# A transformer block on one core: a third x buffer, statistics and normalisations moved to other stages and engines

### What does this kernel compute?

```python
def ln(x): return (x - mean(x)) / sqrt(var(x) + 1e-5)
def binarize(w): return mean(abs(w), axis=1, keepdims=True) * sign(w)
def attn(x):
    Q, K, V = x @ Wq.T + bq, x @ Wk.T + bk, x @ Wv.T + bv
    scores = einsum('bqd,bkd->bqk', Q, K) / sqrt(256)
    p = softmax(scores * gaussian_mask(1024), axis=-1)
    return einsum('bqk,bkd->bqd', p, V) @ Wo.T + bo
def ffn(x):
    h = gelu(x @ binarize(w1).T + b1)     # exact gelu
    return h @ binarize(w2).T + b2
x = x + attn(ln(x))
x = x + ffn(ln(x))
```

### What does the change do?

x lies in three buffers instead of two. The statistics of the batch after next (xin, bn_stats and bn_aggr) move from the attention stage to VectorE's `head`, among the FFN rows; GpSimd makes their reciprocal deviations there. The loads and stores of x are issued behind the last regrouping of a batch, in the projections. ScalarE normalises the next batch's x around the first exponentials of a batch, and, with a bias that GpSimd computes (nmr2), x for the FFN too, which VectorE did; in the last batch VectorE still does it. TensorE turns the next batch's rows directly behind the last scores, ahead of the weighing of tile 4. The keys are split in two places; x2l is laid out by halves, the first hidden column is ordered by halves and starts in other PSUM banks; values and their copies are grouped 3 and 1 instead of 2 and 2. Context lines and declarations are cut.

```diff
-                sp.dma_start(xin[1][:, n * TH:(n + 1) * TH, :],
-                             x_v[1, :, n * TH:(n + 1) * TH, :]).then_inc(x_loaded[1][n], 16)
+            for s in range(1, X_SLOTS):
+                for n in range(N2):
+                    sp.dma_start(xin[s][:, n * TH:(n + 1) * TH, :],
+                                 x_v[s, :, n * TH:(n + 1) * TH, :]).then_inc(x_loaded[s][n], 16)
...
@@ -243,40 +246,38 @@
...
-            def store(b, s, n, done):
-
-                sp.wait_ge(y_set, T * b + TH * done)
-                sp.dma_start(out_v[b, :, n * TH:(n + 1) * TH, :],
-                             xin[s][:, n * TH:(n + 1) * TH, :]).then_inc(y_stored[n], 16)
-
-            def load(b, s, n):
-
-                sp.wait_ge(y_stored[n], 16 * (b + 1))
+            def store(b, n, tiles, done):
+                sp.wait_ge(y_set, T * b + done)
+                sp.dma_start(out_v[b, :, tiles, :], xin[b % X_SLOTS][:, tiles, :]).then_inc(y_stored[n], 16)
+
+            def load(b, n):
+                s = b % X_SLOTS
+                sp.wait_ge(y_stored[n], 16 * (b - X_SLOTS + 1))
                 sp.dma_start(xin[s][:, n * TH:(n + 1) * TH, :],
-                             x_v[b + 2, :, n * TH:(n + 1) * TH, :]).then_inc(x_loaded[s][n], 16)
-
-            def batch(b, s, more, load_more):
+                             x_v[b, :, n * TH:(n + 1) * TH, :]).then_inc(x_loaded[s][n], 16)
+
+            def batch(b, more):
...
+                if b > 0:
+                    for n in range(N2):
+                        store(b - 1, n, slice(n * TH, (n + 1) * TH), T)
+                    if b + 2 < B:
+                        for n in range(N2):
+                            load(b + 2, n)
                 if more:
-                    for q in range(TH - 1):
+                    for q in range(TH):
                         regroup_probs(b + 1, q)
-                first = 1 if more else 0
-                store(b, s, first, 1)
-                if load_more:
-                    load(b, s, first)
-                store(b, s, 1 - first, 2)
-                if load_more:
-                    load(b, s, 1 - first)
-                if more:
-                    regroup_probs(b + 1, TH - 1)
...
             for b in range(B):
-                batch(b, b % 2, b < B - 1, b < B - 2)
-            for n in range(N2):
-                sp.wait_ge(y_stored[n], 16 * B)
+                batch(b, b < B - 1)
+            store(B - 1, 0, slice(0, TH), TH)
+            store(B - 1, 1, slice(TH, T - 1), T - 1)
+            store(B - 1, 1, slice(T - 1, T), T)
+            sp.wait_ge(y_stored[0], 16 * B)
+            sp.wait_ge(y_stored[1], 16 * (B + 1))
...
@@ -301,9 +302,12 @@
...
-
-            def split_keys(b):
-                for n in range(N2):
+                pool.wait_ge(rstd2_set, T * b + q + 1)
+                pool.tensor_scalar(nmr2[:, q:q + 1], mv2[:, q, 0:1], rstd2[:, q:q + 1], -1.0,
+                                   ALU.mult, ALU.mult).then_inc(nmr2_set, 1)
+
+            def split_keys(b, halves):
+                for n in halves:
                     pool.wait_ge(kh_set, N2 * b + n + 1)
...
@@ -333,41 +337,42 @@
...
-            split_keys(0)
+            split_keys(0, range(N2))
...
-            for q in range(TH - 1):
-                lo_probs(0, q)
+            lo_probs(0, 0)
+            rstd_attention(1)
+            lo_probs(0, 1)
+            lo_probs(0, 2)
...
-                rstd_ffn(b, 1)
-                lo_probs(b, 3)
-                rstd_ffn(b, 2)
-                lo_probs(b, 4)
-                if more:
-                    rstd_attention(b + 1)
-                rstd_ffn(b, 3)
-                lo_probs(b, 5)
+                for q in range(1, TH):
+                    lo_probs(b, q + 2)
+                    rstd_ffn(b, q)
+                lo_probs(b, 6)
                 rstd_ffn(b, 4)
-                lo_probs(b, 6)
...
+                if more:
+                    split_keys(b + 1, range(0, 1))
...
-                    split_keys(b + 1)
+                    split_keys(b + 1, range(1, 2))
...
-                        add_bias(b + 1, 1 - s, r)
+                        add_bias(b + 1, (b + 1) % X_SLOTS, r)
+                        if r == 6 and b + 2 < B:
+                            rstd_attention(b + 2)
...
             for b in range(B):
-                batch(b, b % 2, b < B - 1)
+                batch(b, b % X_SLOTS, b < B - 1)
         @block.scalar
...
@@ -496,35 +501,52 @@
...
+            def normalize_ffn(b, s, q):
+                act.wait_ge(nmr2_set, T * b + q + 1)
+                act.activation(xn2[:, q, :], xin[s][:, q, :], ACT.Identity, bias=nmr2[:, q:q + 1],
+                               scale=rstd2[:, q:q + 1]).then_inc(xn2_set, 1)
+
             def batch(b, s, more):
+                if more:
+                    normalize_attention(b + 1, (b + 1) % X_SLOTS, range(TH))
...
+                if more:
+                    normalize_attention(b + 1, (b + 1) % X_SLOTS, range(TH, T))
+                    normalize_ffn(b, s, 0)
...
+                if more:
+                    normalize_ffn(b, s, 1)
...
-                if more:
-                    normalize_attention(b + 1, 1 - s, range(TH))
-                exponentials(b, 7)
                 if not more:
+                    exponentials(b, 7)
...
-                normalize_attention(b + 1, 1 - s, range(TH, T))
+                normalize_ffn(b, s, 2)
+                hi_rows(b + 1, 0)
+                exponentials(b, 7)
                 hi_probs(b, 6)
-                hi_rows(b + 1, 0)
+                normalize_ffn(b, s, 3)
                 hi_rows(b + 1, 1)
+                hi_keys(b + 1, range(0, 1))
                 hi_probs(b, 7)
+                normalize_ffn(b, s, 4)
                 hi_queries(b + 1, range(0, 2))
-                hi_keys(b + 1, range(N2))
+                hi_keys(b + 1, range(1, 2))
+                normalize_ffn(b, s, 5)
                 hi_queries(b + 1, range(2, QG))
+                normalize_ffn(b, s, 6)
                 hi_rows_ffn(b, 0, slot(0))
-                hi_values(b + 1, range(0, 2))
+                normalize_ffn(b, s, 7)
+                hi_values(b + 1, range(0, 3))
                 hi_rows_ffn(b, 1, slot(1))
-                hi_values(b + 1, range(2, VG))
+                hi_values(b + 1, range(3, VG))
...
-                    act.activation(two(g[:, j % G_SLOTS, :]), slot(1 + j % 2), ACT.Gelu, bias=cols[:, j:j + 1],
+                    act.activation(two(g[:, j % G_SLOTS, :]), slot(2 - j % 2), ACT.Gelu, bias=cols[:, j:j + 1],
...
@@ -644,25 +666,47 @@
...
             def head(b, rows_of):
+                r, loads = (b + 1) % X_SLOTS, (b + 1) // X_SLOTS + 1
+
+                def next_stats(tiles):
+                    if b + 1 < B:
+                        dve.wait_ge(x_loaded[r][tiles.start // TH], 16 * loads)
+                        stats_attention(r, tiles)
+
+                def rows_scaled(rows):
+                    if rows_of is not None:
+                        scale_outputs(rows_of, rows)
+
...
-                if rows_of is not None:
-                    scale_outputs(rows_of, range(0, 3))
+                rows_scaled(range(0, 1))
+                next_stats(range(0, 2))
+                rows_scaled(range(1, 2))
+                next_stats(range(2, 4))
+                rows_scaled(range(2, 3))
...
-                if rows_of is not None:
-                    scale_outputs(rows_of, range(3, 5))
+                rows_scaled(range(3, 4))
+                next_stats(range(4, 6))
+                rows_scaled(range(4, 5))
+                next_stats(range(6, 8))
                 turn_probs(b, 1)
-                if rows_of is not None:
-                    scale_outputs(rows_of, range(5, T))
+                rows_scaled(range(5, 6))
+                if b + 1 < B:
+                    dve.wait_ge(stats1, T * (b + 2))
+                    aggregate_attention(b + 1)
+                rows_scaled(range(6, 7))
                 turn_probs(b, 2)
+                rows_scaled(range(7, 8))
                 row_max(b, 3)
+                if b + 1 < B:
+                    center_attention(b + 1)
...
-                lo_rows_ffn(b, 0, kl, slot(0))
+                lo_rows_ffn(b, 0, kl[:, :, half(0)], slot(0))
...
@@ -747,68 +791,39 @@
...
             def batch(b, s, more):
-                r, loads = 1 - s, (b + 1) // 2 + 1
-
-                add_attention(b, s, 0)
-                if more:
-                    dve.wait_ge(x_loaded[r][1], 16 * loads)
-                    stats_attention(r, range(TH, T))
-                row_max(b, 4)
-                turn_probs(b, 3)
-
-                add_attention(b, s, 1)
-                if more:
-                    dve.wait_ge(x_loaded[r][0], 16 * loads)
-                    stats_attention(r, range(TH))
-                normalize_ffn(b, s, 0)
-                row_max(b, 5)
-                turn_probs(b, 4)
-
-                add_attention(b, s, 2)
```

(91 more changed lines are left out.)

### What did one profiled run look like?

How to read it: one execution, slowest core, us unless ns; L and a number is a source line. 1 busy time by engine, 2 the same in 40 slices (tenths; PEclk the granted TensorE clock), 3 DMA queues, 4 the chain that set the end, 5 groups by cost and what they waited for, 6 DMA issues and landing times.

```text
span 1612.8 us, 23904 instructions
## 1 busy us (share of the span) xinstructions
PE 1506.9 (93%) x9421; PEld 1360.3 (84%) x9421; DVE 1095.1 (68%) x1801; ACT 721.6 (45%) x831; POOL 804.1 (50%) x969
## 2 busy tenths in 40 slices
PE   8989899998999989999898998989999899998997
PEld 6779788897888988889887897988889788898886
DVE  7576676857658576675766757576685766857664
ACT  4353453634535254452544526345353453525442
POOL 3454446545454563536644365454544635356443
PEclk9999999999999999999999999999999999999998
DMA  4314214042140513305133140421404124041230
GB/s 150 81 25 96 63 27 118 14 111 47 36 120 3 118 40 64 94 4 126 29 79 79 24 121 14 105 54 27 118 14 118 40 49 110 1 118 40 57 75 26
DMA packets 85915, 106.16 MB, mean 66 GB/s; under 512 B 9374, under 2 KB 77228, under 8 KB 85804
## 3 DMA queue, kind: packets, MB, share of 16 engines
q1 hardware_dynamic: 85776, 104.63, 27.6%
q10 hardware_dynamic: 28, 0.01, 0.0%
HBM read 20.72 MB, written 16.78 MB: 23 GB/s over the span
## 4 chain that ended last, share of the span: by engine, by line
PE 38%; DVE 19%; POOL 16%; DMA 13%; issue 6%; ACT 5%; SPq 5%; POOLq 0%; DVEq 0%
PE ps L1054 13%; DMA prob<-prob 9%; PE ps L871 8%; PE ps L909 5%; PE ps L910 5%; POOL ptl L315 5%; SPq L243 4%; POOL kl L308 4%; DVE pt L590 4%; DVE xn L613 2%; DMA out_dram<-xin 2%; DVE kmf L564 2%; POOL xin L333 2%; ACT xn L447 2%; DVE xin L604 2%
## 5 line engine op out<-in xcount | busy, mean ns | idle before, releaser
L315 POOL TENSOR_TENSOR ptl<-pt,pth 128x512 fp32r<-128x512 f32 x256 | 326.2, 1296 | 60.3 <-ACT pth L452 60.3
L889 PE MATMUL ps<-vh,pth 128*128 128x258 f32 x1024 | 302.6, 295 | 4.4 <-POOL ptl L315 4.4
L891 PE MATMUL ps<-vh,ptl 128*128 128x258 f32 x1024 | 298.5, 291 | 0.0
L890 PE MATMUL ps<-vl,pth 128*128 128x256 f32 x1024 | 296.8, 290 | 0.0
L452 ACT ACTIVATE pth<-pt 128x1024 fp32r<-128x1024 f32 x128 | 135.4, 1058 | 338.3 <-DVE pt L590 337.8
L333 POOL TENSOR_TENSOR xin<-xin,ys 128x256 f32<-128x256 f32 x128 | 94.4, 739 | 356.2 <-DVE ys L643 355.9
L909 PE MATMUL ps<-sgn,gh 128*128 128x256 f32 x1024 | 249.6, 285 | 5.3 <-DVE gl L625 5.3
L439 ACT ACTIVATE prob<-ps,nmax 128x1024 f32<-128x1024 f32 x128 | 142.8, 1116 | 242.4 <-DVE nmax L584 242.2
L910 PE MATMUL ps<-sgn,gl 128*128 128x256 f32 x1024 | 249.1, 285 | 0.0
L590 DVE STREAM_TRANSPOSE pt<-prob 128x1024 f32<-128x1024 f32 x128 | 158.5, 1238 | 87.1 <-DMA prob<-prob 87.1
L889 PEld LDWEIGHTS ps<-vh,pth 128*128 128x128 f32 x1024 | 203.8, 199 | 11.8 <-POOL ptl L315 4.1
(11 more groups left out here) (114 smaller groups left out, 3019.2 us busy)
## 6 DMA issues: line engine op xcount, KB each, us to landing
prob<-prob SPq DMA_DIRECT2D x512, 128.0 KB, 3.5
xin<-in_L_attn_x_dram SPq DMA_DIRECT2D x32, 512.0 KB, 4.9
out_dram<-xin SPq DMA_DIRECT2D x32, 512.0 KB, 3.3
w1s<-in_L_ffn_w_dram SPq DMA_DIRECT2D x1, 1024.0 KB, 10.7
w2s<-in_L_ffn_w_dram SPq DMA_DIRECT2D x1, 1024.0 KB, 12.8
mask_bc<-mask_dram SPq DMA_DIRECT2D x1, 512.0 KB, 7.1
wk<-in_L_attn_Wk_dram SPq DMA_DIRECT2D x1, 256.0 KB, 5.1
wq<-in_L_attn_Wq_dram SPq DMA_DIRECT2D x1, 256.0 KB, 4.9
```

What stands on the lines that cost most here:

```text
L315: pool.tensor_tensor(ptl[:, q % P_SLOTS, half(n)], pt[:, q % P_SLOTS, half(n)], pth[:, q % P_SLOTS, half(n)].bitcast(F32), ALU.subtract).t ...
L889: pe.matmul(with_sum, pth[:, q % P_SLOTS, tile(j)], vh[:, j, :], start=j == 0, stop=False)
L890: pe.matmul(bank, pth[:, q % P_SLOTS, tile(j)], vl[:, j, :], start=False, stop=False)
L891: last = pe.matmul(with_sum, ptl[:, q % P_SLOTS, tile(j)], vh[:, j, :], start=False, stop=j == T - 1)
```

### How fast was the old version?

| what | value |
|---|---|
| median of 3 runs | 1612.24 us (1607.83 to 1615.9) |
| the profiled execution | 1614.63 us, span 1612.8 us |
| granted TensorE clock, mean | 0.972 |
| PE busy | 1506.9 us (93%) |
| DVE busy | 1095.1 us (68%) |
| ACT busy | 721.6 us (45%) |
| POOL busy | 804.1 us (50%) |
| DMA | 106.16 MB, mean 66 GB/s |

### Faster or slower?

New time over old: 0.9333, so faster.

The changed kernel takes 1503.86 us (median of 4 runs, 1503.17 to 1504.61) against 1610.72 us before; the ratio is 0.9333 with a 95% interval of 0.9308 to 0.9359, so 107 us are gone. Forecast were 1540 us, at best 1522.

What follows compares the result with a forecast made beforehand. The prediction took TensorE to bound the kernel, busy 1506.9 of 1612.8 us; 1612 less 85 us of waits plus 12 us of new ones gave about 1540 us, range 1522 to 1580.

Steps and rivals of the forecast that it cites:

- the three waits at the end of a batch: TensorE's waits once a batch: transposes of normalised x 56.8 us, queries 18.1 us, FFN's transposes 10.3 us; together 85.2 us.
- 85 us of waits: TensorE's idle time in its three waits at the end of a batch, 5.7 us a batch, expected to go.
- 12 us of new ones: New waits from extra ScalarE and GpSimd work and the seventh exponential behind a copy, about 0.8 us a batch.
- Early statistics: Next batch's statistics run in the FFN rows, so xn1 is finished before the last scores and L822 waits for nothing.
- the wait for normalised x: TensorE's wait in the transposes (L822) for ScalarE's normalisation, 15 times, 56.8 us, expected to go entirely.
- The transfers leave the stretch in which probabilities are regrouped: Stores and loads of x leave the stretch where probabilities are regrouped; no size was given.
- the second and third wait: TensorE's waits in the queries (L838, 18.1 us) and the FFN's transposes (L917, 10.3 us); most should go.

### Why was the prediction right in direction and too small?

The main cause of the gain is the place of the stores and loads of x. With all engine orders of the transition as before, but the third buffer, the early statistics and the transfers as changed, the kernel took 1531.1 us; with the stores and loads then put back among the FFN rows it took 1602.5 us, 71 us more. With the statistics put back instead it took 1557.7 us. The kernel before, which has both of these as they were, only two x buffers and some smaller orders of its own, took 1608.3 us, measured beside it: 51 us more. So the transfers are worth 71 us beside early statistics and, if the two buffers and the smaller orders cost nothing by themselves, about 51 us beside late ones: the largest part of the 107 either way. Transfers alone put back into the whole changed kernel were not tried: this is shown with the old engine orders only.

The path starts at the next batch's tile 3. SyncE issues in order, and the regrouping of this tile stood behind a store that waits for GpSimd's last addition and a load that waits for this store. Read from the traces, median of batches 1 to 14, in us:

| kernel | issued behind its exponentials | landed behind its issue | tile 3 turned | tile 7 turned |
|---|---|---|---|---|
| before | 1.0 | 7.5 | 11.3 | 35.9 |
| changed | 0.03 | 5.4 | 8.0 | 31.3 |
| changed, old engine orders | 0.02 | 5.4 | 8.0 | 31.4 |
| the same, statistics put back | 0.03 | 5.4 | 8.0 | 32.8 |
| the same, stores and loads put back | 3.6 | 7.1 | 13.6 | 36.8 |

The last two columns count from the start of the batch's first weighing. In the kernel before, a third of tile 3's delay is its late issue and two thirds its slower landing: the last of its four DMAs took 5.5 us from issue to landing instead of 3.5. A load of x, issued directly ahead of it, was still on its way then (747.76 to 752.94 us in one batch). That this load slows it is argued from that; it was not tested alone. With the stores and loads put back the delay is longer than in the kernel before, as GpSimd there makes the moved reciprocal deviation ahead of its last addition. So the 71 us are likely more than the transfers cost in the kernel before.

VectorE works its tiles in order, so additions, row maxima and turnings of all later tiles came late, up to tile 7, and with them the exponentials, the normalisation of x and the copies that the projections wait for.

The Trainium skill's page "DMA: Bandwidth & Descriptors" (section "Anatomy of one DMA — SWDGE (gpsimd) path") says that DMA engines do not wait on semaphores and that every such wait is made by the issuing sequencer before dispatch. The section is about DMAs that GpSimd issues; the traces agree for SyncE's: with the stores and loads put back, the regrouping was issued 0.4 us after the load in front of it (743.69 and 744.13 us), not when its exponentials were ready (740.55).

Point by point:

- *TensorE bounds the kernel, and the three waits at the end of a batch are the loss.* Right about the place. All of the gain lies between the last scores and the hidden layer, on average 34.2 us before and 26.6 us after.
- *85 us of waits go and 12 us of new ones come, and nothing else changes.* This is the step that failed: the sum counted recorded idle time only. It forecast 73 us less idle time, and 79.0 us were measured. It left TensorE's busy time as it was, and that fell by 31.6 us, since in the kernel before the matmuls behind the long wait ran at half the clock. With twelve matmuls a batch in that wait, whose result nobody reads, the clock rose from 0.972 to 0.997 and the busy time of the kernel's own matmuls fell by 28 us. The time stayed (1611.7 us), as the next waits took it up: the remaining waits (65.3 us) and the unread matmuls (41.6 us) add up to 107 us. So 107 us were to be had, not 85. Of the 12 us of new waits none came: after the change no wait of TensorE's matmuls recurs in every batch.
- *Early statistics remove the wait for normalised x.* Right that this wait goes, wrong in the cause. With the old engine orders it was 46.1 us in 14 waits when the statistics were early and the transfers late, and 4.2 us in one wait when the statistics were late and the transfers early. In the changed kernel it came back, 41.8 us, when ScalarE alone normalised late again (one run). Putting the statistics back cost 27 us (1531.1 to 1557.7), and 16 of these came with the reciprocal deviation and the centring alone, which holds VectorE until GpSimd is through. Such a wait could be read from VectorE's waits of before:

```profile
DVE nmr L595 <- POOL rstd L296: 50.5, 15, 3.4
```

- *The transfers leave the stretch in which probabilities are regrouped.* Said in passing, with no time beside it; it was the largest part. The chain of waits before had it in order of time:

```profile
744.39 0.72 POOL xin L333
745.13 2.62 DMA out_dram<-xin
747.76 0.33 SPq L255
748.20 0.55 SPq L243
...
750.10 5.43 DMA prob<-prob
```

- *VectorE loses its FFN normalisations, so most of the second and third wait goes.* With them put back on VectorE alone the kernel lost 9.9 us (1513.8 against 1503.9).

The 107 us are not a sum of parts. Turning the rows late cost 54 us and normalising x late 47 us (one run) when one of them was put back into the changed kernel, but both, with the FFN's normalisation and VectorE's order, cost only 27 us: an order that is changed on one engine alone makes another engine wait. Transfers and statistics overlap too: late statistics cost 27 us beside early transfers, and the whole step from early statistics with late transfers to the kernel before is 6 us (1602.5 to 1608.3).

Of the 72.1 us by which the span grew with the stores and loads put back, 51.7 us are TensorE's idle time and 20.4 us its busy time, with a clock of 0.983 instead of 0.994. Not tried were matmuls that hold the clock in that kernel, and a kernel that only issues this one regrouping ahead of the store.

### What carries over to other kernels?

Read what stands in front of a transfer in its issuing queue and what is on its way beside it: a regrouping was issued 1.0 us late behind a store and a load, its last DMA landed 2 us slower than after the change, and that made a whole stage late. The chain of waits names it. Size a wait of TensorE by its idle time and by the half-clock stretch behind it, since both come back when the cause goes; but filling the idle time buys nothing where a later wait of the same chain takes up what the clock gives. Put back one part and then all of them: single losses of 54 and 47 us stood here for 27 us together. And look whether a part put back stands as it did before: here the transfers put back made the tile later than it had been.

### What did the hardware show?

The same half clock cost nothing in one kernel and 14.4 us in another. Held by twelve unread matmuls a batch in the kernel before, it moved the time by a ratio of 1.0007 [0.999, 1.0024], as VectorE's low parts were the next thing waited for. In the changed kernel with the rows turned late no wait of that kind followed, and nine unread matmuls a batch took the time from 1557.5 to 1543.1 us. The Trainium skill's page "TensorE: Matmul & The Clock Gate" (section "HAM oscillation — how this bites in real kernels") counts the throttled time's lost half as extra time of the kernel. By the mean clocks of the profiled executions that would be an estimate of 40 us in the first kernel (0.972 to 0.997 of 1612.8 us) and 17 us in the second (0.983 to 0.994 of 1555.3 us). The measurement decides: the second comes near it, and in the first none of it came off the time.

Two waits of about 1.3 us a batch, when x was normalised late, went with a clock of 0.991; one of 3.8 us a batch on average, in the kernel before, with 0.972.

The last of the four DMAs that regroup tile 3 took 5.5 us (median) from issue to landing in the kernel before, where a load of x was issued directly ahead of it, and 3.5 us in the changed kernel, where none was.
